# A GNN layer with experts: the edges of each tile by two indirect gathers and transposes, with the counting spread over super-tiles

**Profiler page.** How to read it: one execution, slowest core, us unless ns; L and a number is a source line. 1 busy time by engine, 2 the same in 40 slices (tenths; PEclk the granted TensorE clock), 3 DMA queues, 4 the chain that set the end, 5 groups by cost and what they waited for, 6 DMA issues and landing times.

```text
span 3786.3 us, 62375 instructions
## 1 busy us (share of the span) xinstructions
PE 3553.6 (94%) x20425; PEld 3081.9 (81%) x20425; DVE 2462.0 (65%) x6111; ACT 2195.0 (58%) x3665; POOL 669.2 (18%) x712
## 2 busy tenths in 40 slices
PE   7776888849999999999999999999999999999999
PEld 5555666638888888888888888888888888888888
DVE  6554777846666666666666666666666666666665
ACT  2332444417666666666666666666666666666665
POOL 3334333232102101111021021021010110210000
PEclk9998999969999999999999999999999999999999
DMA  7555555531101101101011011011011010110000
GB/s 177 145 143 138 154 138 144 133 83 29 28 23 34 33 24 29 32 24 35 23 34 35 17 39 29 23 34 31 27 29 32 26 34 23 35 34 17 23 6 12
DMA packets 190927, 199.40 MB, mean 53 GB/s; under 512 B 63428, under 2 KB 170362, under 8 KB 190602
## 3 DMA queue, kind: packets, MB, share of 16 engines
q1 hardware_dynamic: 134362, 124.24, 12.3%
q0 software_dynamic: 26240, 64.08, 6.4%
q10 hardware_dynamic: 30000, 7.07, 1.0%
HBM read 133.00 MB, written 62.32 MB: 52 GB/s over the span
## 4 chain that ended last, share of the span: by engine, by line
PE 77%; POOL 1%; issue 1%; DVE 0%; ACT 0%; ACTq 0%; DVEq 0%; POOLq 0%
PE e_u L1426 46%; PE e_y L1442 24%; PE e_misc L1510 2%; PE e_misc L1478 1%; PE e_misc L1471 1%; PE e_misc L1463 1%; PE e_misc L1452 1%; PE e_misc L1496 1%; PE e_misc L1487 0%; POOL e_adg L1114 0%; POOL e_gat L1112 0%; PE e_misc L1523 0%; PE e_misc L1518 0%; PE e_misc L1517 0%; DVE e_z L1317 0%
## 5 line engine op out<-in xcount | busy, mean ns | idle before, releaser
L1141 ACT ACTIVATE e_h<-e_u,bn_shift,bn_scale 128x500 f32<-128x500 f32 x1280 | 984.5, 769 | 872.7 <-PE e_u L1426 872.6
L1204 DVE TENSOR_TENSOR e_h_lo<-e_h,e_h_hi 128x500 fp32r<-128x500 f32 x1280 | 866.2, 679 | 907.9 <-ACT e_h_hi L1143 898.7
L1143 ACT ACTIVATE e_h_hi<-e_u,bn_shift,bn_scale 128x500 fp32r<-128x500 f32 x1280 | 972.3, 760 | 0.0
L1442 PE MATMUL e_y<-Wo_lo,e_h_hi 128*125 128x256 f32 x2560 | 721.7, 282 | 0.0
L1442 PE MATMUL e_y<-Wo_hi,e_h_hi 128*125 128x256 f32 x2560 | 719.7, 281 | 0.3 <-DVE e_res L1220 0.3
L1442 PE MATMUL e_y<-Wo_hi,e_h_lo 128*125 128x256 f32 x2560 | 718.7, 281 | 0.0
L1426 PE MATMUL e_u<-e_z_hi,fW_hi 128*128 128x500 f32 x1280 | 526.2, 411 | 10.8 <-issue 10.8
L1220 DVE SCALAR_TENSOR_TENSOR e_res<-e_y,e_share,e_res 125x256 f32<-125x256 f32 x1280 | 533.8, 478 | 1.6 <-PE e_y L1442 1.6
L1426 PE MATMUL e_u<-e_z_hi,fW_lo 128*128 128x500 f32 x1280 | 500.9, 391 | 0.0
L1426 PE MATMUL e_u<-e_z_lo,fW_hi 128*128 128x500 f32 x1280 | 500.1, 391 | 0.0
L1426 PE MATMUL e_u<-e_h_hi,fW_hi 128*128 128x500 f32 x1280 | 498.3, 389 | 0.0
(11 more groups left out here) (203 smaller groups left out, 4252.1 us busy)
## 6 DMA issues: line engine op xcount, KB each, us to landing
h_table<-hrow POOLq DMA_DIRECT2D x40, 515.6 KB, 4.7
g_own<-h_table SPq DMA_DIRECT2D x20, 924.0 KB
h_table<-g_res SPq DMA_DIRECT2D x20, 903.0 KB
e_own<-h_table SPq DMA_DIRECT2D x40, 451.5 KB
xin<-in_x SPq DMA_DIRECT2D x40, 448.0 KB
e_res<-in_x SPq DMA_DIRECT2D x40, 448.0 KB
out<-e_res SPq DMA_DIRECT2D x40, 448.0 KB
stage_fW<-in_L_ffn_W ACTq DMA_DIRECT2D x16, 256.0 KB, 7.0
```

The lines of the kernel that those rows point to most:

```text
L1141: nc.scalar.activation(h[l][:, c, :], up[l][:, c, 0:W], ACT.Relu, bias=shift[l][:, e, c:c + 1], scale=scale[l][:, e, c:c + 1])
L1143: nc.scalar.activation(h_hi[l][b][:, c, :], up[l][:, c, 0:W], ACT.Relu, bias=shift[l][:, e, c:c + 1], scale=scale[l][:, e, c:c + 1]).then_ ...
L1204: nc.vector.tensor_tensor(h_lo[l][b][:, c, :], h[l][:, c, :], h_hi[l][b][:, c, :].bitcast(F32), ALU.subtract).then_inc(lo_ready[l], 1)
L1442: ins = nc.tensor.matmul(yp[:, j, :], hh[:, c, j * TN:(j + 1) * TN], ww[:, e, c, :], start=(n == 0), stop=(n == len(terms) - 1))
```

**Timings so far.**

| what | value |
|---|---|
| time, median of 3 | 3795.17 us (3787.98 to 3797.72) |
| the profiled execution: time, span | 3788.01 us, 3786.3 us |
| PE / DVE / ACT / POOL busy | 94% / 65% / 58% / 18% |
| counting matmul, `cnt_p<-before,ones_bf` x80, mean | 314 ns |
| `h_table<-hrow` store, 515.6 KB, issue to landing, median | 4.7 us |

**Computes.**

```python
# x [20000, 256] f32; src, dst [10000] int32, edges sorted by dst
def gat_conv(x, src, dst, W, a_s, a_d, b, heads, ch):   # also one loop edge per node
    h = (x @ W).reshape(-1, heads, ch)
    e = leaky_relu((h*a_s).sum(-1)[src] + (h*a_d).sum(-1)[dst], 0.2)
    ex = exp(e - segment_max(e, dst)[dst])
    alpha = ex / segment_sum(ex, dst)[dst]
    return segment_sum(alpha[:, :, None] * h[src], dst).reshape(-1, heads*ch) + b
h1 = relu(gat_conv(layernorm(x), ..., W1, as1, ad1, b1, 4, 64))
x = x + gat_conv(h1, ..., W2, as2, ad2, b2, 1, 256)
# then 8 experts of 256-256-256 with BatchNorm, mixed by a softmax router:
x = x + experts(layernorm(x))
```

**Modification.** The 160 window loads go. SyncE writes the edge list to DRAM as before, and from it eight copies shifted by 16 edges each, as rows of 128 edges (1 KB). Counting is spread over the super-tiles, two columns in each. Near the end two indirect gathers fetch one row per tile, starting at a multiple of 16 edges, and four transposes turn them into the layout of the windows. SyncE now loads W1, W2, the expert weights and the BatchNorm parameters, and stores h. GpSimd's BatchNorm arithmetic comes after its ring. x is loaded one super-tile further ahead. The ring's set-up (attention columns) no longer stands behind the counting. In the later phases only the preparation of `place` and of the indices goes.

```diff
+        def columns(i, b, k):
+            if isinstance(k, int):
+                return [(4 * b + m, (4 * b + m) % 8) for m in range(4)] if k == 0 else []
+            return [(8 * k + 8 + 2 * b + m, 2 * b + m) for m in range(2)]
...
+            def load(i, b, k):
+                j, r = i + 2, (b + 2) % 4
+                if isinstance(j, int) and j >= NSUPER:
+                    return
+                wait_count(sp, z_ready, j - 3)
+                move_rows(sp, xin[r], row_view(x, j), x_loaded[r])
+
+            def store(i, b, k):
+                sp.wait_ge(hrow_ready, (i + 1) * SUPER)
+                move_rows(sp, row_view(v["h1_table"], i), hrow[b % 2], h_stored[b % 2])
+
+            store_before = stores_later(store, NSUPER, 4)
+
+            def back(i, b, k):
+                store_before(i, b, k)
+                if is_first(i, 0):
+                    sp.wait_ge(pairs_ready, 1)
+                    sp.dma_start(edge_list[0:E, :].rearrange("(p c) t -> p c t", c=ECOLS), pairs[:]).then_inc(list_stored, 16)
+                    sp.wait_ge(list_stored, 32)
+                    flat = edge_list.rearrange("n t -> (n t)")
+                    rows = edge_blocks.rearrange("(q s) c -> q s c", s=SHIFTS)
+                    for n in range(SHIFTS):
+                        first = 2 * ALIGN * n
+                        sp.dma_start(rows[:, n, :], flat[first:first + FULL * 2 * WIN].rearrange("(q c) -> q c", c=2 * WIN)).then_inc(blocks_stored, 16)
+                if isinstance(i, int) and 1 <= i <= len(names):
+                    name = names[i - 1]
+                    for half in range(2):
+                        some = slice(half * NE // 2, (half + 1) * NE // 2)
+                        for n in range(half * NE // 2, (half + 1) * NE // 2):
+                            sp.dma_start(stage[name][:, n], v[name][n].rearrange("(k p) n -> p k n", p=P)).then_inc(stage_loaded[name], 16)
+                if isinstance(i, int) and i >= last_turn:
+                    few = ctx.enter_context(nc.allow_non_contiguous_dma(reason='vectors of parameters, once'))
+                    for q in list(bn)[(i - last_turn) * 3:(i - last_turn) * 3 + 3]:
+                        for n in range(KH):
+                            sp.dma_start(bn[q][:, :, n], v[q][:, n * P:(n + 1) * P].rearrange("e p -> p e")).then_inc(bn_loaded, 16)
...
-            def load(i, b, k):
-                wait_count(sp, z_ready, i - 3)
-                move_rows(sp, xin[b], row_view(x, i), x_loaded[b])
-
-            def fill_windows(i, b, k):
-                if isinstance(i, int) and i == 0:
-                    sp.wait_ge(pairs_ready, 1)
-                    sp.dma_start(edge_list[0:E, :].rearrange("(p c) t -> p c t", c=ECOLS), pairs[:]).then_inc(list_stored, 16)
-                    sp.wait_ge(list_stored, 32)
-                    sp.wait_ge(starts_ready, 1)
-                for j in range(NT // NSUPER):
-                    t = i * (NT // NSUPER) + j
-                    first = sp.value_load(starts_i[0:1, bass.ds(t, 1)], min_val=0, max_val=E)
-                    sp.dma_start(windows[:, bass.ds(t, 1), :],
-                                 edge_list[bass.ds(first, WIN), :].unsqueeze(1)).then_inc(window_loaded, 16)
...
-            ring(sp, NSUPER, load, fill_windows, 4)
-            sp.wait_ge(window_loaded, 16 * NT)
...
+            sp.dma_start(edge_list[E:E + 2 * WIN, :].rearrange("(o e) t -> o e t", o=1), pad).then_inc(list_stored, 16)
+            ring(sp, NSUPER, load, back, 4)
+            for b in range(2):
+                sp.wait_ge(h_stored[b], 32 * (NSUPER // 2))
...
+            def back(i, b, k):
+                if in_loop(k) and b > 0:
+                    low_part(k - 1, b - 1)
+                if is_first(i, last_turn + 2):
+                    pool.wait_ge(block_ready, 1)
+                    pool.wait_ge(blocks_stored, 16 * SHIFTS)
+                    for n, rows in enumerate((P, REST)):
+                        pool.indirect_dma_start(found[0:rows, n, :], None, edge_blocks,
+                                                bass.IndirectOffsetOnAxis(ap=block_i[0:rows, n:n + 1], axis=0)).then_inc(found_loaded, 16)
+
+            ring(pool, NSUPER, power, back, 4)
 
             pool.wait_ge(bn_loaded, 320)
...
-            def store(i, b, k):
-                pool.wait_ge(hrow_ready, (i + 1) * SUPER)
-                pool.sem_inc(v["waits_passed"], 1)
-                pool.dma_start(row_view(v["h1_table"], i), hrow[b % 2][:]).then_inc(h_stored[b], 16)
...
-            for k in range(KD):
-                act.dma_start(W1x[:, k, 0:HID], v["W1"][k * P:(k + 1) * P, :]).then_inc(params_loaded, 16)
-            for k in range(KHID):
-                act.dma_start(W2x[:, k, 0:D], v["W2"][k * P:(k + 1) * P, :]).then_inc(params_loaded, 16)
...
-            for q in bn:
-                for k in range(KH):
-                    act.dma_start(bn[q][:, :, k], v[q][:, k * P:(k + 1) * P].rearrange("e p -> p e")).then_inc(bn_loaded, 16)
-
-            for name in wh:
-                for e in range(NE):
-                    act.dma_start(stage[name][:, e], v[name][e].rearrange("(k p) n -> p k n", p=P)).then_inc(stage_loaded[name], 16)
...
-                    act.wait_ge(h_stored[(b - 2) % 4], 16 * (k if b < 2 else k + 1))
+                    act.wait_ge(h_stored[b % 2], 32 * (2 * k + b // 2))
...
-            for c in range(ECOLS):
-                if c >= 4:
-                    dve.wait_ge(before_used, c - 3)
-                nc.vector.tensor_scalar(before[:, c % 4, :], tile_base[0:EROWS, :], dstf[:, 0, c:c + 1], None,
-                                        ALU.is_gt).then_inc(before_ready, 1)
-
-            dve.wait_ge(counted, 1)
-            nc.vector.tensor_copy(starts[:, 0:NT], cnt_p[:, 0:NT])
-            setup.link(nc.vector.memset(starts[:, NT:NT + 1], float(E)))
...
+            def count(i, b, k):
+                for c, slot in columns(i, b, k):
+                    wait_count(dve, before_used, c - 7)
+                    nc.vector.tensor_scalar(before[:, slot, :], tile_base[0:EROWS, :], dstf[:, 0, bass.ds(c, 1)], None,
+                                            ALU.is_gt).then_inc(before_ready, 1)
+
+            def window_starts():
+                dve.wait_ge(counted, 1)
+                setup.link(nc.vector.tensor_copy(starts[:], cnt_p[:, 0:NT + 1]))
+                nc.vector.tensor_copy(starts_i[:], starts[:, 0:NT]).then_inc(starts_ready, 1)
+                setup.link(nc.vector.tensor_tensor(sizes[:], starts[:, 1:NT + 1], starts[:, 0:NT], ALU.subtract))
+
+            def window_blocks():
+                dve.wait_ge(pe_set, 4)
+                setup.link(nc.vector.tensor_copy(block_i[:], set_p[:, BLOCK:BLOCK + 2]))
+                nc.vector.tensor_scalar(block_i[:], block_i[:], 4, None, ALU.logical_shift_right).then_inc(block_ready, 1)
+                setup.link(nc.vector.tensor_scalar(starts_i[:], starts_i[:], ALIGN - 1, None, ALU.bitwise_and))
+                setup.link(nc.vector.tensor_tensor(sizes[:], sizes[:], starts_i[:], ALU.add))
+                setup.link(nc.vector.tensor_reduce(over[:, 0:1], sizes[:], axis=AX.X, op=ALU.max))
+                setup.link(nc.vector.tensor_scalar(over[:, 1:2], over[:, 0:1], float(WIN) + 0.5, None, ALU.is_gt))
+                setup.link(nc.vector.tensor_tensor(bad[:], cnt_p[:, NT + 1:NT + 2], over[:, 1:2], ALU.add))
+                setup.link(nc.vector.tensor_scalar(bad[:], bad[:], 0.5, None, ALU.is_gt))
+                nc.vector.tensor_copy(bad_i[:], bad[0:1, :])
+                setup.link(nc.vector.tensor_scalar(bad_far[:], bad[:], float(NOWHERE), None, ALU.mult))
+
+            def window_floats():
+                dve.wait_ge(found_loaded, 32)
+                for n, rows in enumerate((P, REST)):
+                    ins = nc.vector.tensor_copy(found_f[0:rows, n].rearrange("p t e -> p e t"),
+                                                found[0:rows, n, :].rearrange("p (e t) -> p e t", t=2))
+                ins.then_inc(found_ready, 1)
+
+            def window_places():
+                dve.wait_ge(pe_set, 5)
+                nc.vector.tensor_copy(windows[:, 0, :], set_p[:, 0:NT])
+                setup.link(nc.vector.tensor_scalar(ad_row, set_p[:, NT:2 * NT], float(N - 1), float(W2COLS // 2), ALU.min, ALU.mult))
+                nc.vector.tensor_scalar(windows[:, 1, :], ad_row, float(W2COLS // 2 - 1), None, ALU.add)
+                nc.vector.scalar_tensor_tensor(out=place[:], in0=set_p[:, NT:2 * NT], scalar=bad_far[:, 0:1], in1=tile_base[:, 0:NT],
+                                               op0=ALU.add, op1=ALU.subtract)
...
                 chain.close()
                 nc.vector.tensor_scalar(vare[b % 2][:], mv[b % 2][:, :, 1], LN_EPS, None, ALU.add).then_inc(var_ready, 1)
+                if is_first(i, 0):
+                    attention_columns()
...
+                if is_first(i, 0):
+                    order_of_edges()
+                count(i, b, k)
```

(154 more changed lines are left out.)

63 lines of the change are left out of this document (20 added, 43 removed).

**Estimate beforehand.** The prediction took SyncE's issue of transfers to pace the first phase, then TensorE. Savings of 55 us in the ring and 20 us at the start, less 20 us at the end, net 55 us: 3740 us, range 3712 to 3768.

**After the run.** Faster: a run takes 1.2% less time than it did.

The changed kernel takes 3748.88 us (median of 4 runs, 3748.08 to 3753.24) beside 3796.44 us before (median of 4, one run more than in the table above; 3787.98 to 3800.14): a ratio of 0.988, with a 95% interval of 0.9862 to 0.9899, so 47.6 us less by the medians. The profiled executions have spans of 3746.8 us and 3786.3 us, 39.5 us apart.

What follows compares the result with a forecast made beforehand.

Steps and rivals of the forecast that it cites:

- SyncE paces the ring, then TensorE does: First phase: SyncE's transfer issue sets the old pace; with it down to about 2 us, TensorE paces at about 5.6 us.
- the row of 4.11 us for four window loads: First phase, per super-tile: SyncE spends 4.11 us on four window loads, after about 1.6 us of reading registers.
- The start: Before the first zT: BatchNorm and weight transfers move away, counting no longer precedes set-up; 47.6 us becomes 25, 20 us saved.
- The gain in the ring: First phase's loop over super-tiles: each falls from 7.0 us to about 5.6 us, 39 x 1.4 = 55 us saved.
- The losses: Last super-tiles: two VectorE waits of about 4 us, twenty BatchNorm loads, GpSimd's chain ending some 10 us late; 20 us charged.
- The strongest other way: First phase: h stores queued behind loads take 11 us, super-tile 7.4 us; with the tail's 20 us, 3810 us; no chance given.

**Why the prediction was right, and where its terms were off.**

**The main cause.** The 160 window loads on SyncE, each with its start read into a register, set the pace of the first phase. In the kernel before, SyncE's round for one super-tile took 7.24 us in the mean of 27, with no wait for another engine, so that x was asked for only every 7.2 us, while TensorE's transposes and products of one super-tile took 4.8 us. Issuing proper is a small part of it: 0.82 us for x and 1.42 us for the four window loads. Reading their starts into registers took 2.06 us, and the rest is further register work and the steps between. Without these loads a super-tile takes 4.95 us instead of 7.23. With them replaced in the kernel before by three plain transfers at the start, and nothing else changed, it took 3746.4 us, as little as the whole change (3748.9 us); with them put back into the changed kernel it took 3852.4 us. Loading x further ahead in the kernel before, the rival explanation, gave nothing (3797.5 us beside 3794.5).

**The direction and the total.** The forecast was 3740 us, from 3712 to 3768; measured were 3748.9 us. The step "SyncE paces the ring, then TensorE does" was right. It took the row of 4.11 us for four window loads as issue, though; that row holds their register instructions too, and the four issues in it are 1.4 us. The sum does not hang on this, as all of it goes with the loads. That the total came so near is in part luck, as the terms show. They are read at the moments when ScalarE evacuates zT, the transposed rows of a super-tile (numbered from 0 to 39).

**The start.** Counting was to leave the start and ScalarE to issue few transfers there: 20 us were forecast, and the first zT came 21.2 us earlier (27.71 us against 48.93). In the kernel before it was ScalarE's issuing that ended last, at 47.6 us; TensorE had the first transposes ready at 42.3 us.

**The gain in the ring was set too low.** The prediction took 5.6 us for a new super-tile, with two counting matmuls of 0.31 us each and some gaps, and 7.0 us for an old one: 55 us in all. In the stretch from zT 7 to zT 35 a super-tile took 7.23 us before and 4.95 after, and these 28 super-tiles alone gave 63.8 us. Two counting matmuls take 0.31 us together: their records overlap, so that the mean of 314 ns of one is no measure of what it adds (in the kernel before, 80 of them kept TensorE busy for 17.1 us). The gaps are small: from 89 to 226 us TensorE waited for VectorE 5.4 us in all.

**The losses were set too low as well, and this step missed.** The prediction charged 20 us, all of it to the end of the phase. The end cost 17.1 us more than before. Of these, 7.4 us lie from zT 35 to zT 39, where VectorE waits for TensorE between the normalisations (4.8 and 6.9 us, where about 4 us each were forecast), and 9.7 us behind the last zT. With the BatchNorm loads moved to the start the way from the last zT to the next phase shrank by 11.3 us, so it was these loads and GpSimd's arithmetic behind them that ended the phase. What the prediction did not see are 25.4 us from the first zT to zT 7. Two things make most of them. First, the eight shifted copies of the edge list, of which the prediction had no term: SyncE needed 20.76 us to issue them at 24 GB/s, and x stood behind them. With 80 rows in each copy instead of 79 they took 5.04 us, and zT 7 came 8.8 us earlier. The Trainium skill, in "DMA: Bandwidth & Descriptors", section "Why a DMA increments its semaphore by 16 and not by 1", says that a transfer runs on the largest number of DMA engines up to 16 that divides the slowest dimension of both sides; for 79 rows that is 1 and for 80 rows 16. The trace agrees in kind: a DMA share under a tenth at 24 GB/s with 79 rows, and 0.4 to 0.5 at 99 to 147 GB/s with 80.

Second, the 24 weight loads of 256 KB. Before, they were issued from 26 to 48 us, when ScalarE had evacuated no zT; now they fall into the running ring and fill the DMA engines (260 to 377 GB/s), and x waits for them. With the weights spread over the ring instead, zT 7 came 10.0 us earlier, though the kernel as a whole then took 29.6 us longer. Of these 8.8 and 10.0 us, 2.1 and 1.5 us are an earlier first zT, which leaves 15.2 of the 25.4 us, and the two were not tried in one kernel. Of the rest, some 4 us are no loss of the ring's pace: the kernel before had worked ahead while ScalarE was issuing, and its second zT followed the first at once (two in 1.90 us), where the changed kernel took 4.8 us. What remains is open.

**The sum.** In the profiles 21.2 + 63.8 - 25.4 - 17.1 = 42.5 us, where 20 + 55 - 20 = 55 us were forecast. Over all 39 super-tiles from the first zT to the last the ring gave 31.0 us (6.66 us each before, 5.87 after), where 55 were forecast. It gained more than expected in its even stretch and lost more than expected around it, and by the medians the total came within 9 us.

**The strongest other way did not come.** It said that h stores behind x and weights would take 11 us to land, so that with two buffers a super-tile takes 7.4 us. A super-tile took 4.95 us from zT 7 to zT 35, and in the whole phase no wait of ScalarE for a stored buffer shows.

**What to carry to other kernels.**

Add up what each issuing engine does in one round of a loop, register instructions included, as you do for the compute engines: SyncE with 7.2 us of register work and issue in a round of 4.8 us of matmuls was the limit, and asking for x earlier did not help. Look into a row that merges several transfers before calling it issue. When transfers are moved out of a loop or off the start, ask what they now collide with: the start, where the ring did not run yet, was a good place for 6 MB of weights. Give one-off copies a row count that is a multiple of 16 (80 and not 79 here), and put nothing that ends a phase on a chain behind late element-wise loads.

**What the runs showed of the hardware.**

- The address of a transfer can cost more than its issue. A window load whose start is read from a tile into a register held SyncE for 0.36 us of issue and 0.51 us of reading in the mean (0.26 to 2.17 us), and with the other register instructions the loads of a round followed each other by 1.35 us in the mean, 1.20 us at the least.
- The number of rows of a transfer can hold up the engine that issues it. Eight copies from DRAM to DRAM of about 80 KB took SyncE 20.76 us to issue as 79 rows and 5.04 us as 80 rows.
- The stall spreads to the other queue. In the stretch of the copies of 79 rows, a pair of BatchNorm loads took ScalarE up to 6.45 us to issue, and all ten pairs 41.2 us, against 12.9 us in the kernel before. The first zT came 26.8 us later than without those loads.
- Few transfers are not always cheap to issue: three with 20,480 elements of 8 bytes in all held SyncE for 31.1 us (1.5 ns for each element), for 19 us of which ScalarE was issuing the expert weights.
- A ring that runs at its limit has little slack for bursts. Three loads of 256 KB in every fourth super-tile, 6.3 MB in all, made the next phase begin 28.9 us later, though the DMA engines had been busy for only 0.68 of the time.
- TensorE's granted clock was 0.93 in a stretch of the kernel before in which it was busy for 69% of the time, and 1.00 after, when it was busy for 97%. After TensorE had stood still for 4.4 us in the changed kernel, its 16 matmuls at 245.9 us took 5.41 us instead of 3.73, and after a stand of 3.6 us in the kernel with the weights spread they took 5.70 us. The granted clock of the changed kernel was 0.83 from 250 to 275 us. So an idle stretch can cost more than its own length.
